# Start of a linear attention kernel: kernel slabs ahead of low rank matrices, and a gate layer with four PSUM banks

## The diff under test

The four kernel slabs are loaded right behind x tile 1, the low rank matrices behind x tile 3, each with a semaphore of its own, and only the identity is loaded early of the constants. TensorE transposes tiles 0 and 1 and runs their gate matmuls first, then the transposes of tiles 2 and 3, the mixing of both batches' matrices, and the rows of pairs 0 and 1. The gate layer uses four banks in turn instead of two (tiles 14 and 15 the first two). The shared part of the B matrices is split for both batches at once, over 128 partitions, ahead of the low rank part, which is then written over it. ScalarE and VectorE handle tiles 4 to 7 and the rows of pairs 0 and 1 before they split batch 1's mixed matrices. The logits are transposed into pS instead of pQ.

```diff
         x_in = [sem(f"x_in{i}") for i in range(CH)]
-        lora_in = sem("lora_in")
+        lora_a_in = sem("lora_a_in")
+        lora_b_in = sem("lora_b_in")
...
         gl_sig = [sg, yw]
-        gl_bank = [pK, pO]
...
+        def gate_bank(n):
+
+            return gl_bank[n % 4] if n < 14 else gl_bank[n - 14]
+
+        def rows_bank(r):
+
+            return [pQ, pG][r] if r < 2 else [pC, pZ][r % 2]
...
             order = prologue_order()
             x_tile(0)
-            sp.dma_start(cst[:, :], consts[:, 0:4 * P]).then_inc(cst_in, 16)
+            sp.dma_start(ident, consts[:, 0:P]).then_inc(cst_in, 16)
             x_tile(1)
-            sp.dma_start(la, lora_a.rearrange("(t p) i -> p t i", p=P)).then_inc(lora_in, 16)
-            sp.dma_start(lb, lora_b.rearrange("(t p) o -> p t o", p=P)).then_inc(lora_in, 16)
+            for k in range(KERN):
+                slab_load(k, k, 0, kern[k * P:(k + 1) * P, :])
             x_tile(2)
             x_tile(3)
-            for k in range(KERN):
-                slab_load(k, k, 0, kern[k * P:(k + 1) * P, :])
+            sp.dma_start(la, lora_a.rearrange("(t p) i -> p t i", p=P)).then_inc(lora_a_in, 16)
+            sp.dma_start(lb, lora_b.rearrange("(t p) o -> p t o", p=P)).then_inc(lora_b_in, 16)
+            sp.dma_start(cst[:, P:4 * P], consts[:, P:4 * P]).then_inc(rest_in, 16)
...
             def lora_matrices(b):
-                pe.wait_ge(lora_in, 32)
+                pe.wait_ge(lora_a_in, 16)
                 pe.wait_ge(p0["mix"], b + 1)
                 abank, bbank = [(pQ, pG), (pC, pZ)][b]
                 for kt in range(KT):
@@ -655,6 +666,7 @@
                         last = mm(abank[:, kt * P:(kt + 1) * P], la[:, t, kt * P:(kt + 1) * P], mix[b][:, t, :],
                                   t == 0, t == NT - 1)
                 last.then_inc(p0["a_eff"], 1)
+                pe.wait_ge(lora_b_in, 16)
                 for t in range(NT):
...
                 b, q = r // LB, r % LB
-                pe.wait_ge(p0["ab_lo"], b + 1); pe.wait_ge(p0["shared_lo"], b + 1)
-                if r < 2:
+                pe.wait_ge(p0["ab_lo"], b + 1); pe.wait_ge(p0["ash_lo"], b + 1)
+                if 2 <= r < 4:
                     pe.wait_ge(p0["ab_lo"], 2)
                 pe.wait_ge(ln_xl, after(2 * r + 1))
-                bank = [pC, pZ][r % 2]
-                if r >= 2:
+                bank = rows_bank(r)
+                if r >= 4:
                     pe.wait_ge(ax_lo, after(r - 2)); pe.wait_ge(p0["logits_sb"], r - 1)
...
                     pe.wait_ge(w_lo_done, after(KERN - 1))
-                if n >= 2:
-                    pe.wait_ge(gl_z, after(n - 2))
+                if n in (2, 3):
+                    pe.wait_ge(ax_lo, after(n - 2)); pe.wait_ge(p0["logits_sb"], n - 1)
+                if n >= 4:
+                    pe.wait_ge(gl_z, after(n - 4 if n < 14 else n - 2))
                 pe.wait_ge(ln_xl, after(n))
                 tok = slice(i * C, (i + 1) * C)
-                bank = gl_bank[i % 2]
+                bank = gate_bank(n)
                 for kt in range(KT):
                     w = slice((SK + kt) * 512, (SK + kt + 1) * 512)
...
             pe.wait_ge(cst_in, 16)
-            pe.wait_ge(ones_done, 1)
             x_transpose(0)
             x_transpose(1)
-            lora_matrices(0)
+            gate_layer_kernel(0)
+            gate_layer_kernel(1)
             x_transpose(2)
             x_transpose(3)
+            lora_matrices(0)
             lora_matrices(1)
-            for r in range(TILES // 2 - 1):
-                if r == 0:
-                    gate_layer_kernel(0)
-                    gate_layer_kernel(1)
-                    lora_rows(0)
-                else:
+            lora_rows(0)
+            lora_rows(1)
+            x_transpose(4)
+            x_transpose(5)
+            gate_layer_lora(0)
+            gate_layer_lora(1)
+            for r in range(1, TILES // 2 - 1):
+                if r > 1:
                     lora_rows(r)
-                    if r == TILES // 2 - 2:
-                        lora_rows(r + 1)
-                    gate_layer_kernel(2 * r)
-                    gate_layer_kernel(2 * r + 1)
+                if r == TILES // 2 - 2:
+                    lora_rows(r + 1)
+                gate_layer_kernel(2 * r)
+                gate_layer_kernel(2 * r + 1)
...
-            pe.wait_ge(p0["z"], 1)
             first_head(0)
-            pe.wait_ge(p0["g"], 1); pe.wait_ge(ax_lo, after(7))
+            pe.wait_ge(p0["g"], 1); pe.wait_ge(ax_lo, after(7)); pe.wait_ge(rest_in, 16)
+            pe.wait_ge(ones_done, 1)
             mm(pC[:, :], tri, soft[3], True, True).then_inc(p0["cum"], 1)
...
+                bank = rows_bank(r)
                 act.wait_ge(ax_pe, after(r))
                 f(x_rows[r // LB][0][:, q * 256:(q + 1) * 256], bank[0:2 * RANK, 0:256], ACT.Copy).then_inc(ax_hi, 1)
                 f(dtT[r // 2][:, r % 2 * 256:(r % 2 + 1) * 256], bank[2 * RANK:3 * RANK, 0:256], ACT.Copy
                   ).then_inc(p0["logits_sb"], 1)
-            def shared_hi(b):
-                act.wait_ge(small_in, 7 * 16)
-                f(a_shared(b, 0), ashwin_all, ACT.Copy)
-                f(b_shared(b, 0), bsh_all[b], ACT.Copy).then_inc(p0["shared_hi"], 1)
+            def shared_hi():
+                act.wait_ge(small_in, 9 * 16)
+                f(b_all(0), bsh_all, ACT.Copy).then_inc(p0["shared_hi"], 1)
+                for b in range(BATCH):
+                    f(a_shared(b, 0), ashwin_all, ACT.Copy).then_inc(p0["shared_hi"], 1)
             def lora_hi(b):
                 abank, bbank = [(pQ, pG), (pC, pZ)][b]
                 act.wait_ge(p0["a_eff"], b + 1)
                 f(a_lora(b, 0), abank[:, :].rearrange("p (m r) -> p m r", r=RANK), ACT.Copy)
-                act.wait_ge(p0["b_eff"], b + 1)
+                act.wait_ge(p0["b_eff"], b + 1); act.wait_ge(p0["shared_lo"], 1)
                 for q in range(LB):
                     last = f(b_lora(b, 0, q), bbank[q * RANK:(q + 1) * RANK, :], ACT.Copy)
                 last.then_inc(p0["ab_hi"], 1)
@@ -974,28 +990,36 @@
             tile_rstd(1)
             x_hi(0)
             x_hi(1)
-            shared_hi(0)
+            for k in range(KERN):
+                w_hi_at(k, k, 16, SK + k)
             tile_rstd(2)
             tile_rstd(3)
-            lora_hi(0)
+            shared_hi()
             x_hi(2)
             x_hi(3)
-            for k in range(KERN):
-                w_hi_at(k, k, 16, SK + k)
+            lora_hi(0)
             tile_rstd(4)
             tile_rstd(5)
+            rows_hi(0)
+            rows_hi(1)
+            x_hi(4)
+            x_hi(5)
+            tile_rstd(6)
+            tile_rstd(7)
             lora_hi(1)
-            shared_hi(1)
-            for r in range(TILES // 2 - 1):
-                rows_hi(r)
+            act.wait_ge(rest_in, 16)
+            f(ones_r[:, :], ones, ACT.Copy).then_inc(ones_done, 1)
+            for r in range(1, TILES // 2 - 1):
+                if r > 1:
+                    rows_hi(r)
                 if r == TILES // 2 - 2:
                     rows_hi(r + 1)
                 coming = [n for n in (2 * r + 4, 2 * r + 5) if n < TILES]
-                if r > 0:
+                if r > 1:
                     for n in coming:
                         tile_rstd(n)
-                    tile_sigmoid(2 * r - 2)
-                    tile_sigmoid(2 * r - 1)
+                tile_sigmoid(2 * r - 2)
+                tile_sigmoid(2 * r - 1)
                 for n in coming:
                     x_hi(n)
                 if 4 <= r <= 5:
...
                     last = minus(b_lora(b, 1, q), bbank[q * RANK:(q + 1) * RANK, :], b_lora(b, 0, q))
                 last.then_inc(p0["ab_lo"], 1)
             statistics(0)
+            normalise(0)
             statistics(1)
-            normalise(0)
             normalise(1)
+            x_lo(0)
+            x_lo(1)
+            for k in range(KERN):
+                w_lo(k, k, SK + k)
+            statistics(2)
+            statistics(3)
             mixture(0)
             mixture(1)
-            x_lo(0)
-            x_lo(1)
-            statistics(2)
-            statistics(3)
             normalise(2)
             normalise(3)
             x_lo(2)
+            x_lo(3)
             lora_lo(0)
-            x_lo(3)
-            for k in range(KERN):
-                w_lo(k, k, SK + k)
             statistics(4)
             statistics(5)
             normalise(4)
             normalise(5)
+            rows_lo(0)
+            rows_lo(1)
+            x_lo(4)
+            x_lo(5)
+            statistics(6)
+            statistics(7)
+            normalise(6)
+            normalise(7)
             lora_lo(1)
-            for r in range(TILES // 2 - 1):
-                if r > 0:
-                    pre_silu(2 * r - 2)
-                    pre_silu(2 * r - 1)
-                rows_lo(r)
+            for r in range(1, TILES // 2 - 1):
```

(56 more changed lines are left out.)

## The computation

```python
xn = layernorm(x)                                  # x: (2, 1024, 512), float32
# attention part: 32 query heads, 8 key/value heads, D 128, chunks of 128 tokens
dt = softplus(xn @ Win.T + dt_bias); g = dt * -exp(A_log_bias)
s = rmsnorm(chunked_linear_attention(q, k, v, dt, g)) * silu(xn @ Wg.T) @ Wo.T
# gate layer
base = xn @ kernel + bias                          # kernel: (512, 512)
xf = xn.reshape(8, 256, 512)
A_eff = einsum('bn,nri->bri', gate, lora_A)        # 8 requests, 16 LoRAs, rank 32
B_eff = einsum('bn,nor->bor', gate, lora_B)
delta = einsum('bor,btr->bto', B_eff, einsum('bri,bti->btr', A_eff, xf))
delta += einsum('or,btr->bto', lora_B_shared, einsum('ri,bti->btr', lora_A_shared, xf))
out = x + s * silu(base + delta)
```

## Where the time went without the edit

| | before |
|---|---|
| median of 3 | 1870.38 us |
| the profiled execution | 1869.88 us, span 1868.0 us |
| PE busy | 1812.8 us (97%) |
| DVE busy | 1296.1 us (69%) |
| ACT busy | 1236.7 us (66%) |
| POOL busy | 1322.8 us (71%) |
| PE busy, tenths in the first 5 of 40 slices (46.7 us each) | 5 9 9 8 9 |
| PE busy from 0 to 60 us, in stretches of 10 us | 1.94, 2.90, 10.00, 7.64, 6.47, 10.00 |

### Its profile

The page is one execution under the profiler, slowest core; times in us unless marked ns, Lnnn a source line. Parts: engine busy times, 40 slices in busy tenths (PEclk is TensorE's granted clock), DMA queues, the critical chain, the costliest instruction groups (busy, mean ns, idle before and its releaser), DMA issues. The chain is left out here.

```text
span 1868.0 us, 29193 instructions
## 1 busy us (share of the span) xinstructions
PE 1812.8 (97%) x8264; PEld 1449.7 (78%) x8264; DVE 1296.1 (69%) x2515; ACT 1236.7 (66%) x2396; POOL 1322.8 (71%) x1072
## 2 busy tenths in 40 slices
PE   5998999999999999999999999999999999999995
PEld 4776888878787878888787788878888887878774
DVE  5575677767766776767677767776667676766674
ACT  4565766677666767676666666766676767666663
POOL 2345767777776767777788877777776777767674
PEclk9999999999999999999999999999999999999998
DMA  7322212121111112121343211121121212111112
GB/s 232 113 91 69 62 46 63 43 71 39 62 56 51 59 48 63 33 79 39 131 141 101 79 57 57 41 66 52 51 67 40 67 30 82 39 62 56 51 62 85
DMA packets 69596, 127.69 MB, mean 68 GB/s; under 512 B 7504, under 2 KB 8096, under 8 KB 69536
## 3 DMA queue, kind: packets, MB, share of 16 engines
q1 hardware_dynamic: 68880, 125.33, 21.2%
q0 software_dynamic: 656, 1.64, 0.3%
HBM read 114.10 MB, written 12.85 MB: 68 GB/s over the span
## 5 line engine op out<-in xcount | busy, mean ns | idle before, releaser
L482 PE MATMUL pO<-wh,yq 128*128 128x512 f32 (+1 forms) x1032 | 347.7, 397 | 5.6 <-POOL yq L1418 5.6
L1418 POOL TENSOR_TENSOR yq<-yw,yq 128x512 fp32r<-128x512 f32 x128 | 208.9, 1632 | 152.0 <-ACT yq L780 147.8
L1413 POOL TENSOR_TENSOR yw<-yw,s 128x512 f32<-128x512 f32 x128 | 164.9, 1288 | 187.2 <-ACT yw L780 187.1
L1428 POOL TENSOR_TENSOR wl<-raw,wh 128x512 fp32r<-128x512 f32 x214 | 272.9, 1299 | 0.0
L1071 DVE SCALAR_TENSOR_TENSOR pS<-pS,scal,dec 128x128 f32<-128x128 f32 x512 | 144.9, 352 | 166.9 <-PE pS L482 135.5
L482 PE MATMUL pQ<-xh,wh 128*128 128x512 f32 x512 | 249.9, 488 | 0.0
L482 PEld LDWEIGHTS pO<-wh,yq 128*128 128x128 f32 (+1 forms) x1032 | 194.9, 189 | 52.0 <-issue 6.0
L482 PE MATMUL pG<-xh,wh 128*128 128x512 f32 x512 | 212.2, 415 | 0.0
L482 PE MATMUL pO<-wl,yq 128*128 128x512 f32 x512 | 203.1, 397 | 0.0
L482 PE MATMUL pG<-xh,wl 128*128 128x512 f32 x512 | 202.5, 396 | 0.0
L482 PE MATMUL pG<-xl,wh 128*128 128x512 f32 x512 | 200.8, 392 | 0.0
(11 more groups left out here) (201 smaller groups left out, 4458.4 us busy)
## 6 DMA issues: line engine op xcount, KB each, us to landing
raw<-wstream SPq DMA_DIRECT2D x224, 256.0 KB, 2.9
gb<-decay_rows SPq DMA_DIRECT2D x128, 256.0 KB, 3.2
acc<-x SPq DMA_DIRECT2D x16, 256.0 KB, 8.4
fg<-gate_layer SPq DMA_DIRECT2D x16, 256.0 KB, 3.3
fx<-x SPq DMA_DIRECT2D x16, 256.0 KB, 3.4
out<-fg SPq DMA_DIRECT2D x16, 256.0 KB, 2.1
x_hi<-xh SPq DMA_DIRECT2D x2, 1024.0 KB, 4.9
x_lo<-xl SPq DMA_DIRECT2D x2, 1024.0 KB, 7.4
```

Source lines behind the costliest of these rows:

```text
L482: return nc.tensor.matmul(o, l, r, start=start, stop=stop)
L1413: tt(heads(yw[:, :]), heads(yw[:, :]), chunk_of(s_v, s), ALU.mult).then_inc(g_t, 1)
L1418: tt(yl[:, :], yw[:, :], yh[:, :].bitcast(F32), ALU.subtract).then_inc(g_yl, 1)
L1428: tt(slab(wl, k), part(raw, slot), slab(wh, k).bitcast(F32), ALU.subtract).then_inc(w_lo_done, 1)
```

## Forecast, written ahead of the run

TensorE, busy 97% of the span, was taken to bound the kernel. Gains of 9.5 us idle time and 3.5 us bias waits, 13 us, less 1 us for new waits, gave 1858.4 us, 8 times in 10 between 1852.5 and 1864.5.

## Measured

New time over old: 0.9976, so close to no change.

The changed kernel takes 1865.43 us (median of 17 runs, 1863.11 to 1867.57) against 1869.57 us before (17 runs, 1867.32 to 1875.35): ratio 0.9976, 95% interval 0.9969 to 0.9983, or 4.5 us (3.2 to 5.8) faster. The forecast was 1858.4 us, with 1852.5 to 1864.5 as the range. The profiled run after is the fastest of its 17 (1863.11 us, granted clock 0.992 against a mean of 0.990), so the traces lie 6.8 us apart, 2.3 us more than the ratio gives.

What follows compares the result with a forecast made beforehand.

Steps and rivals of the forecast that it cites:

- The start: TensorE up to the shared rows of pair 2: idle time falls from 21.0 to about 11.5 us, 9.5 us gained.
- the wait for the split of batch 1: TensorE ahead of the rows of pair 2: about 2 us of waiting, as the split comes behind tiles 6 and 7.
- The slow start: TensorE's slow first products, 6.57 against 3.74 us, move to the gate matmuls: neither gained nor doubled, give or take 1 us.
- this lead: TensorE's 9.5 us less idle time ahead of the rows of pair 2, counted in full as kernel time saved.
- The sum: Whole kernel: 9.5 us of idle time and 3.5 us of bias waits give 13 us, less 1 us for new waits.
- new waits that VectorE and ScalarE might bring: Small new waits on VectorE and ScalarE, for which 1 us was taken off the gain.
- four banks save 3.5 us: Gate layer: TensorE's 4.9 us of waits for the bias addition go, but for 1.4 us ahead of gate layer 14.
- The slower outcome: VectorE delays batch 1's split and bias additions, so later pairs wait some 17 us: 1874 us; chance of slower 0.02.

## Afterwards

### Why the prediction was wrong

The main cause of the outcome: from the second pair of gate tiles on, the prologue is paced by a ring through ScalarE and VectorE of 10.8 us a pair and more (10.75, 11.01 and 11.67 us in the kernel after; 10.76, 11.01 and 11.65 us in the kernel before), while TensorE needs 9.5 us for the first of these. (A pair is two gate tiles; the ring is: bias additions on VectorE, two sigmoids on ScalarE, then the high part of the next x tiles there, their low part, the rows' low part and the next statistics on VectorE.) The change starts that ring 6.4 us earlier (ScalarE's high part of x tile 6 at 54.74 us, 61.17 us before), and that is what the trace gains by the first head's queries: 6.6 us. What TensorE had gained beyond it is waited away. Of the 6.4 us, 2.4 come from the first bias addition (49.73 against 52.13 us); the rest from the first sigmoid standing 1.2 us behind it and no longer 5.2 us (50.92 and 57.35 us), as the statistics of tiles 6 and 7 now run ahead of both. The kernel became 4.5 us faster (ratio 0.9976, 0.9969 to 0.9983), where 12 us were forecast.

- **The start: the idle time was nearly right, the lead was larger for a reason not forecast.** It was said that TensorE would reach the rows of pair 2 some 9.5 us earlier, by that much less idle time and the same work, with the slabs in lora_a's place and no wait for the low rank matrices. It reached them 11.8 us earlier (49.95 against 61.77 us). Idle time ahead of them fell by 8.8 us, from 21.0 to 12.3 us: the first gate matmul was at 12.94 us, not 11.5 us, and the wait for the split of batch 1 1.52 us, not 2. The other 3.0 us are the same work done faster, which had been put at nothing, give or take 1 us. The slow start cost the first set of mixture products 2.8 us before (6.57 against 3.74 us) and the first two gate tiles about 1.3 us after (7.04 against 5.8 us); and the kernel before ran at a granted clock of 0.59 from 46 to 50 us, behind a wait of 3.53 us, where the kernel after had 1.00. The slabs ahead are needed for the gain: with the order of loads alone undone, the first gate matmul came at 22.00 us and the kernel took 1874.74 us, 9.3 us more than the changed kernel.
- **The step that failed: that this lead stays to the end.** The sum took every us of TensorE's idle time saved as a us off the kernel, and allowed 1 us for new waits that VectorE and ScalarE might bring. The transposes then waited 5.7 us in three waits for normalised tiles, the first 3.18 us. Against the kernel before, 2.3 us of the 5.2 us lost between the rows of pair 2 and the queries are longer waits (8.4 us in five against 6.1 us in six), and the other 2.9 us are slower work. That fits the granted clock, 0.83 from 50 to 60 us and 0.59 from 64 to 68 us, where the kernel before has 0.99 and 1.00. So the 3.0 us of faster work were lost again, and what is left is idle time: 8.8 us less ahead of the rows of pair 2, 2.3 us more behind them, 6.5 us in all where 12 were forecast. With batch 1's matrices split first, TensorE idled 4.85 us more ahead of the low rank part of gate tile 0 and reached the rows of pair 2 at 58.16 us, 8.2 us later, and the kernel took 1864.59 us, no more than the changed one.
- **The second step that failed: that four banks save 3.5 us.** The waits for the bias addition were where the ring showed, not what held TensorE. With four banks alone in the kernel before, those waits turned into waits of 3.8 us for normalised tiles, and it took 1871.27 us (ratio 1.0011); with two banks from tile 4 on, the changed kernel took 1865.01 us (ratio 0.9976), the same as with four.
- **The proof that it is the ring.** With two of the three functions of each sigmoid cut to one column (most of their result is then missing from the gate), which takes about 1.7 us of ScalarE off each pair and nothing off TensorE, the kernel before took 1863.35 us (ratio 0.9966) and the changed one 1857.51 us (0.9934). ScalarE was busy only 62% of the stretch from 60 to 110 us in the kernel before: it wasn't short of time, it stood in the ring. In the kernel before the waits for the bias addition between 46 and 110 us went with two banks kept, the pairs followed at 9.5 us with TensorE never waiting, and the mean granted clock stayed what it was (0.993). In the changed kernel part of the 7.9 us can be the clock: 0.992 on average against 0.990. The slower outcome that the forecast named, VectorE delaying later pairs by 17 us in all, did not come, but its mechanism was nearer to what happened than the sum.
- **What stays open.** The two traces lie 6.8 us apart and the ratio gives 4.5 us; the profiled run of the changed kernel was the fastest of its 17, and no trace of a slower one was taken, so it isn't shown where the 2.3 us lie. The mean granted clock of the changed kernel's 17 runs is 0.9904, that of 37 runs of the kernel before 0.9927; the difference times 1865 us, an estimate, is some 4 us more lost to the lower clock. How much of that falls where TensorE sets the pace isn't shown either, so the lower clock may share in the missing gain beside the ring. The edit that would take the high parts of x ahead of the sigmoids was not tried.

### What to carry to other kernels

Before idle time of the busiest engine is booked as a gain, follow the engine that ends the wait one full period back: if the distance between its same instructions (here 10.76 us) is longer than the busy engine's work for that period (9.5 us), a ring of other engines sets the pace, and more buffers or an earlier start of the busy engine only move the wait. In such a ring look for a long piece of work that nobody in it needs (here two sigmoids, 3.8 us, ahead of the high part that VectorE waits for); an engine that is half idle can still be what the ring is made of. An earlier start is worth what it gives to the first pass of the ring; here nothing more of it was seen.

### What the runs showed of the hardware

A wait of TensorE of about 3 us cost it more than its length. In the kernel after, the granted clock was 0.98 from 60 to 64 us, across a wait of 3.18 us that ended at 61.77 us, and 0.59 from 64 to 68 us, which is mostly the lower of its two levels, 1.2 GHz; in the kernel before, without that wait, it was 1.00 in both stretches. In the busy times of the kernel after (granted clock in the third column from the right) this is seen so:

```profile
60.00:64.00 4.00, 2.23 (x12) 1.69 (x13) 1.99 (x5) 3.15 (x8) 0.29 (x1) 0.98 1.05 409
64.00:68.00 4.00, 4.00 (x17) 3.20 (x17) 1.87 (x3) 2.71 (x6) 2.26 (x2) 0.59 0.39 149
```

Four us at 0.59 lose about 1.6 us of matmul time, an estimate. In the kernel after the ring hid this loss: the next high part of x on ScalarE followed the sigmoids without a wait. In the changed kernel with short sigmoids ScalarE waited 1.29 us for the transposes behind them. The kernel before has such a stretch too, behind its wait of 3.53 us that ended at 46.64 us:

```profile
46.00:50.00 4.00, 3.36 (x16) 3.39 (x17) 0.54 (x2) 0.54 (x2) 3.92 (x2) 0.59 0.18 70
```
The Trainium skill, "TensorE: Matmul & The Clock Gate", section "What's actually happening", says that the throttled clock is the default and that activity releases it; the traces agree, as the clock fell behind waits and was back at 1.00 from 68 us on, with TensorE at work throughout. In the kernel before, the waits of 0.35 to 1.21 us between 63 and 108 us left the clock at 1.00. Between those and the waits of 3 us lies the wait of 1.52 us for batch 1's low parts: behind it the clock was 0.83 from 50 to 60 us in the kernel after, and 1.00 in the changed kernel with short sigmoids, which has the same wait. So waits drawn together into one long one can cost more than the same sum in short ones, and behind equal waits the clock differed between executions.
